# A raw copy of turned x2, and eight stored weights in a cleared probability matrix

## The edit

Turned x2 is copied raw from its PSUM bank into `blur_in` as soon as its moments are taken, and ScalarE normalises it there, in place, in the next step; the turn of x2, its moments, root and shift move one step ahead, and `shift_c` has four buffers. The replacement and the masked product are gone. Stage A writes zeros over the probability matrix; in stage C GpSimd sends, for each pair, eight indirect stores of 128 single weights to the places of the eight largest logits. The exponentials over all logits stay, for their sum.

```diff
+        zeros = sb("zeros", [P, TOK], scope=scope_a)
...
-        shift_c = sb("shift_c", [P, 2, SUB], scope=scope_c)
+        shift_c = sb("shift_c", [P, 4, SUB], scope=scope_c)
...
-        MASK_AT = {9: 0, 10: 1, 11: 2, 12: 3}
-        TOP_AT, EXP_AT, PLACE_AT, MARK_AT, GATHER_AT, CHOSEN_AT, SUM_AT, POOLED_AT, STORE_AT = 5, 6, 6, 8, 8, 12, 13, 14, 14
+        TOP_AT, EXP_AT, PLACE_AT, SCALE_AT, GATHER_AT, SCATTER_AT, CHOSEN_AT, SUM_AT, POOLED_AT = 5, 6, 6, 8, 8, 10, 12, 13, 14
...
+                if has(0) and c % 2 == 0:
+                    part = c % (2 * IMG_TILES) // 2 * TOK
+                    dst = (prob_dram[c // (2 * IMG_TILES), :, part:part + TOK] if isinstance(r, int) else
+                           prob_dram[bass.ds(r + c // (2 * IMG_TILES), 1), :, part:part + TOK].rearrange("a p n -> p (a n)"))
+                    sp.dma_start(dst, zeros[:]).then_inc(prob_zeroed, 16)
...
+            pool.memset(zeros[:], 0.0).then_inc(ones_set, 1)
...
-                if has(8) and c >= 0:
-
-                    if not isinstance(r, int) or c >= 8:
-                        wait_c(sp, gated, r, c - 8)
+                if has(9) and c >= -1:
+
+                    if not isinstance(r, int) or c >= 7:
+                        wait_c(sp, gated, r, c - 7)
                         sp.sem_inc(passed, 1)
-                    load(r, c + 8)
+                    load(r, c + 9)
...
-                pair, m = pair_of(r, c)
-                if pair is not None and m == STORE_AT:
-                    sp.wait_ge(masked, 4 * pair + 8)
-                    sp.sem_inc(passed, 1)
-                    dst = (prob_dram[pair, :, :] if isinstance(r, int)
-                           else prob_dram[bass.ds(pair, 1), :, :].rearrange("a p n -> p (a n)"))
-                    sp.dma_start(dst, prob[:]).then_inc(prob_stored, 16)
...
-                if has(4):
-                    n = c + 4
+                if has(5):
+                    n = c + 5
                     wait_c(pe, x2_ready, r, n)
-                    wait_c(pe, blur_in_ready, r, n - 2)
+                    wait_c(pe, x2_copied, r, n - 2)
                     turn(p_x2[n % 2], x_ring[:, n % PT, :], x2_turned)
...
-                    act.wait_ge(prob_stored, 16 * pair + 16)
+                    act.wait_ge(exp_ready, 2 * pair + 2)
                     exponentials(0)
                     act.wait_ge(weight_ready, pair)
-                    act.activation(weight[:], top8[:], ACT.Exp, bias=exp_bias[:]).then_inc(weight_exp, 1)
+                    if not isinstance(pair, int) or pair:
+                        act.wait_ge(scattered, 8 * 16 * pair)
+                    act.activation(weight_raw[:], top8[:], ACT.Exp, bias=exp_bias[:]).then_inc(weight_exp, 1)
+                if has(4):
+                    n = c + 4
+                    wait_c(act, shift_c_ready, r, n)
+                    wait_c(act, x2_copied, r, n)
+                    for j in range(SUB):
+                        at = blur_in[:, n % 8, j * P:(j + 1) * P]
+                        ins = act.activation(at, at, ACT.Identity, bias=shift_c[:, (n - 5) % 4, j:j + 1],
+                                             scale=root[:, (n - 5) % 4, j:j + 1])
+                    ins.then_inc(blur_in_ready, 1)
...
-                if has(4):
-                    n = c + 4
-                    wait_c(act, shift_c_ready, r, n)
-                    wait_c(act, blurred, r, n - 5)
-                    for j in range(SUB):
-                        at = slice(j * P, (j + 1) * P)
-                        ins = act.activation(blur_in[:, n % 8, at], p_x2[n % 2][:, at], ACT.Identity,
-                                             bias=shift_c[:, n % 2, j:j + 1], scale=root[:, c % 4, j:j + 1])
-                    ins.then_inc(blur_in_ready, 1)
+                if has(5):
+                    n = c + 5
+                    wait_c(act, parts_c_done, r, n)
+                    wait_c(act, blurred, r, n - 6)
+                    act.activation(blur_in[:, n % 8, :], p_x2[n % 2], ACT.Copy).then_inc(x2_copied, 1)
...
+                    if has(5):
+                        wait_c(pool, mom_c_ready, r, c + 5)
                     pool.tensor_tensor(var_sum[:, k, lo:hi], mom[:, k, lo:hi, 1], both_eps[:, lo:hi], ALU.add).then_inc(var_ready, 1)
-                    if has(4):
+                    if has(5):
                         pool.tensor_tensor(minus_c[:, k, :], mom[:, k, 0:SUB, 0], minus_one[:], ALU.mult).then_inc(minus_ready, 1)
-                    if has(0) and (not isinstance(r, int) or c >= 0):
-                        alone(pool, blur_in_ready, 2 * PT * r + c + 1)
+                    if has(1) and (not isinstance(r, int) or c >= -1):
+                        alone(pool, blur_in_ready, 2 * PT * r + c + 2)
                     if not isinstance(r, int) or c >= 6:
                         alone(pool, root_stored, 16 * (PT * r + (c - 4) // 2))
-                    wait_c(pool, var_ready, r, c + 4)
+                    wait_c(pool, var_ready, r, c + 5)
                     pool.tensor_tensor(root[:, c % 4, lo:hi], var_sum[:, k, lo:hi], half8[:, lo:hi], ALU.pow).then_inc(root_ready, 1)
-                    if has(4):
-                        wait_c(pool, root_ready, r, c + 4)
-                        wait_c(pool, minus_ready, r, c + 4)
-                        wait_c(pool, blur_in_ready, r, c + 2)
-                        pool.tensor_tensor(shift_c[:, k, :], minus_c[:, k, :], root[:, c % 4, 0:SUB], ALU.mult)\
+                    if has(5):
+                        wait_c(pool, root_ready, r, c + 5)
+                        wait_c(pool, minus_ready, r, c + 5)
+                        pool.tensor_tensor(shift_c[:, c % 4, :], minus_c[:, k, :], root[:, c % 4, 0:SUB], ALU.mult)\
...
+                if has(7):
+
+                    n = c + 7
...
-                    alone(pool, row_ready, pair + 1)
+                    alone(pool, row_ready, 2 * pair + 2)
...
+                if pair is not None and m == SCATTER_AT:
+
+                    alone(pool, weight_exp, pair + 1)
+                    for k in range(8):
+                        pool.indirect_dma_start(
+                            out=prob_dram.rearrange("q p n -> (q p n)").unsqueeze(1),
+                            out_offset=bass.IndirectOffsetOnAxis(ap=spot[:, k:k + 1], axis=0),
+                            in_=weight_raw[:, k:k + 1], in_offset=None).then_inc(scattered, 16)
...
-            def token_moments(r, n, given, src, parts, parts_done, first, ready, used, back):
+                dve.memset(image_base[half * E:(half + 1) * E, :], float(half * T)).then_inc(base_set, 1)
+            dve.wait_ge(base_set, 4)
+
+            def token_moments(r, n, given, src, parts, parts_done, k, first, ready, used):
...
-                    wait_c(dve, s, r, n - back + ahead, per=per)
+                    wait_c(dve, s, r, n - 2 + ahead, per=per)
...
-                    ins = dve.bn_aggr(mom[:, n % 2, first + j, :], parts[:, n % 2, j, :])
+                    ins = dve.bn_aggr(mom[:, k, first + j, :], parts[:, n % 2, j, :])
...
+                        alone(dve, scattered, 8 * 16 * pair)
                     dve.max_index(place[:], top8[:], logits[:, slot, :]).then_inc(top_step, 1)
-                    dve.wait_ge(top_step, 3 * pair + 2)
+                    dve.wait_ge(top_step, 2 * pair + 2)
+                    base = line_base[:, pair:pair + 1] if isinstance(pair, int) else line_base[:, bass.ds(pair, 1)]
+                    dve.tensor_scalar(spot[:], place[:], base, None, ALU.add).then_inc(row_ready, 1)
...
-                if m == MARK_AT:
-
-                    alone(dve, exp_ready, 2 * pair + 2)
-                    dve.match_replace(logits[:, slot, :], top8[:], logits[:, slot, :], LOW).then_inc(top_step, 1)
+                if m == SCALE_AT:
+
+                    alone(dve, exp_ready, 2 * pair + 4)
                     dve.tensor_tensor(exp_sum[:, 2:3], exp_sum[:, 0:1], exp_sum[:, 1:2], ALU.add).then_inc(exp_inv_ready, 1)
-                if m in MASK_AT:
-                    at = slice(MASK_AT[m] * QUARTER, (MASK_AT[m] + 1) * QUARTER)
-                    if MASK_AT[m] == 0:
-                        dve.wait_ge(exp_inv_ready, 3 * pair + 1)
-                        dve.reciprocal(exp_inv[:], exp_sum[:, 2:3]).then_inc(exp_inv_ready, 1)
-                        dve.wait_ge(top_step, 3 * pair + 3)
-                    dve.scalar_tensor_tensor(prob[:, at], logits[:, slot, at], LOW, prob[:, at], ALU.is_equal, ALU.mult)\
-                       .then_inc(masked, 1)
-                    if MASK_AT[m] == 1:
-                        dve.wait_ge(exp_inv_ready, 3 * pair + 2)
-                        dst = sum_inv[:, pair:pair + 1] if isinstance(pair, int) else sum_inv[:, bass.ds(pair, 1)]
-                        dve.tensor_copy(dst, exp_inv[:]).then_inc(exp_inv_ready, 1)
-                        dve.wait_ge(weight_exp, pair + 1)
```

(96 more changed lines are left out.)

## The program it belongs to

```
# layer 0
x = x + hermite_conv(ln_c(x));  t = tokens(x);  t = t + recurrence(ln_t(t));  x = image(t)
# layer 1
x = x + blur(ln_c(x), kernel)                      # depthwise, 4 x 4 taps
t = tokens(x); n = ln_t(t)
logits = einsum('bsd,ed->bse', n, gate_w) + gate_b
probs = softmax(logits, axis=1)                    # over the 4096 tokens, for each expert
topv, topi = top_k(probs, 8)                       # eight tokens for each image and expert
pooled = sum_k topv[k] * n[topi[k]]
out = expert_ffn(pooled, weight1, weight2)
t = t + outputs                                    # outputs[topi[k]] += topv[k] * out
x = image(t)
```

## The kernel as it stood

| what | value |
| --- | --- |
| median of 3 runs | 5171.03 us (5169.97 to 5182.0) |
| profiled execution, its time / its span | 5181.77 us / 5179.8 us |
| busy in the span: PE, DVE, ACT, POOL | 4354.1, 4095.7, 1536.5, 2078.2 us |
| mean granted TensorE clock | 0.909 of full speed |

### Profiler output for the unedited kernel

The page is one execution under the profiler, slowest core; times in us unless marked ns, Lnnn a source line. Parts: engine busy times, 40 slices in busy tenths (PEclk is TensorE's granted clock), DMA queues, the critical chain, the costliest instruction groups (busy, mean ns, idle before and its releaser), DMA issues. The chain is left out here.

```text
span 5179.8 us, 76282 instructions
## 1 busy us (share of the span) xinstructions
PE 4354.1 (84%) x15697; PEld 2395.6 (46%) x15697; DVE 4095.7 (79%) x12864; ACT 1536.5 (30%) x3499; POOL 2078.2 (40%) x2514
## 2 busy tenths in 40 slices
PE   8999999999999999999969848776777777744777
PEld 4444444444444444444434316555555555522333
DVE  8999999999999999999968647788888888851444
ACT  2222222222222222222217634443344443410000
POOL 3333333333333333333310008777677777730000
PEclk9999999999999999999989869888898898967666
DMA  2333333333333333333349997677676776749999
GB/s 75 110 108 95 109 94 108 94 108 106 96 111 91 111 91 112 100 102 109 93 170 376 399 343 243 223 238 222 218 246 218 231 246 206 245 169 352 368 413 369
DMA packets 497466, 973.14 MB, mean 188 GB/s; under 512 B 111216, under 2 KB 113712, under 8 KB 484848
## 3 DMA queue, kind: packets, MB, share of 16 engines
q1 hardware_dynamic: 492528, 960.58, 55.9%
q0 software_dynamic: 4608, 9.58, 0.8%
HBM read 530.62 MB, written 439.35 MB: 187 GB/s over the span
## 5 line engine op out<-in xcount | busy, mean ns | idle before, releaser
L545 PE MATMUL psum<-basis,herm 128*128 128x512 f32 x4608 | 2146.2, 593 | 0.0
L545 PEld LDWEIGHTS psum<-basis,herm 128*128 128x128 f32 x4608 | 819.5, 191 | 737.6 <-issue 671.4
L701 DVE SCALAR_TENSOR_TENSOR basis<-z,basis 128x512 f32<-128x512 f32 x1792 | 1127.1, 675 | 0.0
L596 ACT ACTIVATE z<-psum 128x512 f32<-128x512 f32 x256 | 152.9, 597 | 1936.1 <-PE psum L531 1936.1
L624 POOL TENSOR_TENSOR rstd<-var_eps,minus_half 128x4 f32<-128x4 f32 x512 | 680.3, 1329 | 40.2
L622 POOL TENSOR_TENSOR var_eps<-moments,eps_t 128x4 f32<-128x4 f32 x256 | 141.2, 551 | 1338.5 <-DVE moments L679 902.8
L1058 PE MATMUL psum<-band,blur_in 128*128 128x320 f32 (+4 forms) x2944 | 674.9, 384 | 0.0
L1099 ACT ACTIVATE blur_in<-psum,shift_c,root 128x128 f32<-128x128 f32 x1024 | 385.7, 457 | 768.2 <-POOL shift_c L1148 761.1
L1058 PEld LDWEIGHTS psum<-band,blur_in 128*128 128x128 f32 x2944 | 550.6, 212 | 115.9 <-issue 25.2
L674 DVE BATCH_NORM_STATS2 sub_stats<-psum 128x6 f32<-128x128 f32 x2048 | 450.8, 280 | 2.9 <-PE psum L562 1.7
L1143 POOL TENSOR_TENSOR root<-var_sum,half 128x8 f32<-128x8 f32 (+1 forms) x262 | 424.8, 1621 | 0.7
(11 more groups left out here) (138 smaller groups left out, 5261.1 us busy)
## 6 DMA issues: line engine op xcount, KB each, us to landing
chunk<-wx_dram SPq DMA_DIRECT2D x40, 2048.0 KB, 19.7
token_dram<-tokens SPq DMA_DIRECT2D x256, 260.0 KB, 5.0
x_in<-in_x_dram SPq DMA_DIRECT2D x256, 256.0 KB, 3.0
x_dram<-x SPq DMA_DIRECT2D x256, 256.0 KB, 2.0
rstd_rows<-rstd_dram SPq DMA_DIRECT2D x256, 256.0 KB, 3.3
wx_dram<-wx SPq DMA_DIRECT2D x32, 2048.0 KB, 6.6
y_dram<-chunk SPq DMA_DIRECT2D x32, 2048.0 KB, 18.7
x_ring<-x_dram SPq DMA_DIRECT2D x256, 256.0 KB, 4.1
```

The lines of the kernel that those rows point to most:

```text
L545: mm = pe.matmul(p_conv[c % 2][:], herm[:, k, :], basis[:, c % 2, k, :], start=(k == 0), stop=(k == DEG))
L701: dve.scalar_tensor_tensor(basis[:, k, d, :], z2[:, k, :], float(CENTRE[d]), basis[:, k, d - 2, :], ALU.subtract, ALU.mult).then_inc(basis ...
```

## Expected

VectorE paced stage C, with loop waits; GpSimd would become fullest. VectorE's 9.6 us a pair less, a looser loop and added stores gave 85.5 us instead of 94.6, 145 us less: 5026 us, range 4960 to 5095.

## Timing with the edit

New time over old: 1.0106, so slower.

The changed kernel takes 5228.28 us (median of 4 runs, 5226.86 to 5230.76) and the kernel before, measured beside it, 5171.27 us: a ratio of 1.0106 with a 95% interval of 1.0093 to 1.0118. It is slower by 57 us, where 145 us less were forecast.

A forecast was written before the change was run, and what follows sets the result against it.

The forecast's parts named there:

- The prices: Stage C: eight indirect stores 10.6 us a pair on GpSimd, ScalarE's copy about 0.6 us a tile; GpSimd 81, VectorE about 67.
- The step that failed: Stage C: with GpSimd fullest at 81 us and VectorE at about 67, a pair takes about 85.5 us instead of 94.6.
- the gain of a looser loop: Stage C: copying x2 early frees its bank, loosening the loop by one GpSimd and ScalarE pass; no separate size given.
- The gain on VectorE: Stage C: removing replacement and masked products saves VectorE 9.6 us a pair, 154 us in all, most on the path.
- The slower case that was named: Stage C: stores hold GpSimd 10.6 us, VectorE waits in full (170 us), the 154 us were waiting; about 5190 us; slower 0.04.

## Afterwards

### Why the prediction was wrong

The main cause: eight indirect stores hold GpSimd for 10.1 us a pair in one step, 162 us in all, and 129 us of that come out as time of the kernel, while the 154 us of work taken from VectorE, together with the 2 MB stores that left stage C with it, are worth 72 us. With the stores left out the changed kernel took 5102.97 us (a ratio of 0.9856 to the kernel before), with them the ratio is 1.0106, and with GpSimd held for 10.1 us by products on a tile that nothing reads, and no store, 1.0106 again.

**The prices were right.** Forecast were 10.6 us a pair for the stores, 0.6 us for the copy, 81 us a pair of GpSimd and 67 of VectorE. Measured were 10.1 us and 0.58 us; in a pair of 97.5 us VectorE is busy for 138.64 / 200 x 97.5 = 67.6 us and GpSimd, with 4.8 us for the issue of 16 indirect transfers, for 79.2 us.

**The step that failed is from these sums to the pair.** The forecast added the stores to GpSimd's busy time, found GpSimd the fullest engine at 81 us, still below the pair, and let it only take back part of the gain of a looser loop. A pair of 94.6 us less VectorE's 9.6 us is 85.0 us, and 85.5 us were forecast: so with VectorE's work counted in full, the stores less what the looser loop gives were put at 0.5 us a pair, and no row gave that figure. Measured were 129 us for the stores, 8.1 us a pair, and nothing that shows for the loop. The sum takes the engines for queues that run beside each other. They are bound together in each step: VectorE may not write moments before GpSimd has used those of two steps earlier, and TensorE can't turn an x2 that GpSimd hasn't added. In the trace VectorE came to a stop 7.6 us after the block of stores began and lost 6.9 us, and GpSimd in turn waited for moments while VectorE was in its long operations. In the changed kernel GpSimd sat idle for 6.1 us while VectorE searched for the eight places and then made the moments that it had fallen behind with:

```profile
3704.93 4.42 DVE L1260 FIND_INDEX8 place<-top,logits 128x8 uint32<-128x4096 f32 x1
```

```profile
3713.14 0.20 POOL L1150 TENSOR_TENSOR var_sum<-mom,both_eps 128x8 f32<-128x8 f32 x1 [6.13 <-DVE mom L1242]
```

Each engine waits while the other is held, and so the pair takes 97.5 us with neither of them over 82% busy.

**The gain on VectorE was sized at its busy time.** The 154 us of replacement and masked products were taken as mostly on the path. Much of them stood in or just ahead of the steps in which GpSimd issued its gathers and VectorE would have waited: in 17.1 us from the start of the gathers VectorE was busy for 13.30 us before and 7.40 us after. Of the 13.30 us, 3.0 were the removed work itself; the rest was the tiles' usual work, more of it than in the 7.40 us, as it seems because the replacement, 4.4 us just ahead of the gathers, had put VectorE behind. What the removed work is worth depends on what else blocks. Taken out where only the gathers block, with the 2 MB stores (the kernel before with the raw copy alone at 0.9995, the change without its indirect stores at 0.9856), they gave 1.39%, 72 us; how much of this is the 2 MB stores' was not run by itself. Put back beside the gathers and the new stores, they added 0.2%, 11 us, a difference that noise nearly covers.

**The sum.** The VectorE work and the 2 MB stores give 72 us less, the block 129 us more, the copy nothing: 57 us more. These are steps from one run to the next, from the kernel before to the changed one, so they add up to the measured 57 us by their making, and that is no further evidence.

**The copy does nothing for the time.** It was to loosen the loop by one GpSimd and ScalarE pass. With the old probabilities it changed 5177.27 to 5174.59 us (0.9986 to 1.0005). ScalarE's idle time before its normalisation did fall, from 768 to 596 us in the changed kernel. But the wait of TensorE's turn of x2 only changed what ends it. Its group by line in stage C, in the kernel before, with the raw copy alone, and in the changed kernel:

```profile
L1020 PE MATMUL psum<-ident,x_ring 128*128 128x128 f32 x1024 | 183.8, 309 | 279.8 <-ACT blur_in L1099 230.2 <-POOL x_ring L1160 48.8
```

```profile
L1021 PE MATMUL psum<-ident,x_ring 128*128 128x128 f32 x1024 | 187.5, 313 | 270.0 <-POOL x_ring L1165 268.7
```

```profile
L1025 PE MATMUL psum<-ident,x_ring 128*128 128x128 f32 x1024 | 184.5, 309 | 362.8 <-POOL x_ring L1174 362.1
```

Before, it waited mostly for ScalarE's normalisation; with the copy it waits nearly as long for GpSimd's addition.

**The slower case that was named** was nearly right in its mechanism: stores that hold GpSimd in one step and make VectorE wait there, 170 us in all, with VectorE's 154 us having been waiting time. It was given 5190 us and a chance of 0.04. Its sum doesn't follow from its words: 5171 + 170 - 154 is 5187, which takes the 154 us off in full, where work that was waiting time would take off nothing and the time be 5341 us. Measured were 129 us and 72 us, so that 5190 us came near is in part luck. The trace of the kernel before had the sign of it: from the start of the gathers, a block of the same kind and length, VectorE was busy for 13.30 of 17.1 us.

The profile ends an indirect store at 0.97 us. The Trainium skill, page "Perfetto Trace Analysis", section "DMA Instruction — SWDGE (GPSIMD)", says that the end of such an instruction in the profile is that of the making of its descriptors, and not that of the transfer. The runs agree with this: with GpSimd work of the same length in place of the stores the kernel took the same time, so these rows are time of the engine. The page "DMA: Bandwidth & Descriptors" of the Trainium skill, section "Issuing engines are not separate DMA queues", calls the time that starting a DMA takes on the issuing sequencer usually small beside the DMA itself. Here the time on the issuing engine, 0.97 us and 0.29 us of issue for each store, was the whole cost that showed.

What stays open: the stores moved three steps later, to where VectorE sums the chosen rows, took a ratio of 1.0037, a gain of 36 us or 2.2 us a pair, with 0.8 us of overlap with that sum in the trace. VectorE was then busy for 10.29 of 17.1 us from the first store, against 7.50 us in the changed kernel, as it seems because it had fallen behind in the sum. That place matters is shown; how much of the gain is this lag and how much the greater distance from the gathers is not. Stores spread one by one over the steps, or a third buffer for the moments, were not tried.

### What to carry to other kernels

Between engines that are coupled within a step or two, the price of a block isn't its share of the fuller engine's slack: look in the timeline for what the other engine does during a block of the same kind. Work that fills another engine's block, or that puts its own engine behind just ahead of it, is cheap to keep and yields little when it is taken out; here 154 us of it were worth 72 us beside one block, with the 2 MB stores counted in, and 11 us beside two. An indirect transfer is to be counted as a run of the engine that issues it, here 0.96 to 0.97 us and 0.3 us of issue each. Such a run may be cheaper right behind a long operation of the other engine: with the block moved to the end of VectorE's sum, 36 of the 129 us came back.

### What was not expected of the hardware

An indirect store of 128 single f32 weights costs GpSimd 0.97 us, as much as a gather of 128 rows of 130 f32 (0.96 us). On GpSimd the product of a tile with itself took 0.98 us for 500 columns (6.88 us for seven), where the addition of x1 and y, two tiles and one of them read with a stride, took 1.53 us for 512.
